# Decoder layer with routed experts: the first layer transposed, its weights fetched a tile at a time, gelu with the b1 column as bias

## The diff under test

w1 no longer lies in SBUF. The host lays it out as one block of 128 rows for each expert, with the four b1 columns of the expert behind its 512 columns (and one block of zeros for tiles past the end), and SyncE fetches the block of a tile's expert beside its rows, into one of six slots; the length of a list is made a power of two so that the expert is found from the row by division. TensorE's first layer now has the w1 piece as the stationary operand and the turned rows as the moving one, so the hidden tile comes out with its 512 units on the partitions, in four pieces of 128 tokens. ScalarE applies gelu to each piece with the b1 column as bias and writes `hT` directly. Gone are the b1 matmul, the four turns, `hg`, and VectorE's copy of 512 columns. ScalarE also copies the tile's ids into `tnew`, which VectorE did, and waits for `ids_kept` before it; the row copy of t+1 now stands ahead of the gelu of t. The second layer's result alternates between two PSUM banks.

```diff
-CAP = TOK + P
+CAP = 2 * TOK
+WROW = FF + FC
...
-        w1s = sb("w1s", [P, NE * FF]); w2s = sb("w2s", [P, NE * FC * P])
+        w2s = sb("w2s", [P, NE * FC * P])
...
-        xr = sb("xr", [P, NX, ROW]); xrT = sb("xrT", [P, GT, P])
-
-        hg = sb("hg", [P, GT, FF]); hT = sb("hT", [P, GT, FF])
+        xr = sb("xr", [P, NX, ROW]); w1t = sb("w1t", [P, NX, WROW]); xrT = sb("xrT", [P, GT, P])
+
+        hT = sb("hT", [P, GT, FF])
...
-            sp.dma_start(bf[:, 0, :], b12).then_inc(S["bias_in"], 16)
-            sp.dma_start(w1s[:, :], w1).then_inc(S["experts_in"], 16)
+            sp.dma_start(bf[:, 0, :], b2).then_inc(S["bias_in"], 16)
             sp.dma_start(w2s[:, :], w2).then_inc(S["experts_in"], 16)
...
                     sp.dma_start(xr[:, slot, :], lists[bass.ds(at, P), :]).then_inc(rows_in[slot], 16)
+                    row = at // CAP * P
+                    sp.dma_start(w1t[:, slot, :], w1b[bass.ds(row, P), :]).then_inc(w1_in[slot], 16)
...
-                        e = pe.value_load(tab[0:1, 1, bass.ds(t, 1)], min_val=0, max_val=NE - 1)
-                        experts[s] = e
+                        slot = par * GT + s
+                        pe.wait_ge(w1_in[slot], 16 * (k + 1))
                         if not whole or t >= GT:
                             at_least(pe, S["gelu"], t - GT + 1)
-                        mm(ps[:, 1 + s, :], ones3[:, :], bias[:, bass.ds(e * FF, FF)], start=True, stop=False)
                         pe.wait_ge(S["rowT_copied"], t + 1)
-                        mm(ps[:, 1 + s, :], xrT[:, s, :], w1s[:, bass.ds(e * FF, FF)],
-                           start=False, stop=True).then_inc(S["hidden"], 1)
+                        for c in range(FC):
+                            last = mm(ps[:, 1 + s, c * P:(c + 1) * P], w1t[:, slot, c * P:(c + 1) * P],
+                                      xrT[:, s, :], start=True, stop=True)
+                        last.then_inc(S["hidden"], 1)
                     if not whole or t + 1 < NT:
                         if s < 2:
                             turn_rows(t + 1, k, par * GT + s + 1)
                         else:
                             turn_rows(t + 1, k if par == 0 else k + 1, (1 - par) * GT)
-                    if not whole or (1 <= t < NT + 1):
-                        sb_ = (s - 1) % GT
-                        pe.wait_ge(S["gelu"], t)
-                        if not whole or t - 1 >= GT:
-                            at_least(pe, S["hidT_copied"], t - GT)
-                        for c in range(FC):
-                            last = tr(ps[:, 4 + sb_, c * P:(c + 1) * P], hg[:, sb_, c * P:(c + 1) * P], ident)
-                        last.then_inc(S["hidT"], 1)
                     if not whole or (2 <= t < NT + 2):
+
                         sc = (s - 2) % GT
-                        if sc not in experts:
-                            experts[sc] = pe.value_load(tab[0:1, 1, bass.ds(t - 2, 1)], min_val=0, max_val=NE - 1)
-                        e = experts[sc]
-                        if not whole or t > 2:
-                            at_least(pe, S["res_ready"], t - 2)
-                        mm(Y, ones3[:, :], bias[:, bass.ds(e * P + NE * FF, P)], start=True, stop=False)
-                        pe.wait_ge(S["hidT_copied"], t - 1)
+                        e = pe.value_load(tab[0:1, 1, bass.ds(t - 2, 1)], min_val=0, max_val=NE - 1)
+                        Y = ps[:, 4 + (par * GT + s) % 2, 0:P]
+                        if not whole or t > 3:
+                            at_least(pe, S["res_ready"], t - 3)
+                        mm(Y, ones3[:, :], bias[:, bass.ds(e * P, P)], start=True, stop=False)
+                        pe.wait_ge(S["gelu"], t - 1)
...
+            def copy_rows(t, n, s, slot):
 
                 act.wait_ge(S["rowT"], t + 1)
                 if not isinstance(t, int) or t >= GT:
                     at_least(act, S["hidden"], t - GT + 1)
+                if not isinstance(t, int) or t >= NX:
+                    at_least(act, S["ids_kept"], n - 1)
+                A(tnew[:, slot:slot + 1], xr[:, slot, P + 1:ROW], ACT.Identity)
                 A(xrT[:, s, :], ps[:, 0, 0:P], ACT.Identity).then_inc(S["rowT_copied"], 1)
 
-            copy_rows(0, 0)
+            copy_rows(0, 0, 0, 0)
 
             def group(n, k, par):
                 whole = isinstance(n, int)
                 for s in range(GT):
                     t = n * GT + s
+                    if not whole or t + 1 < NT:
+                        copy_rows(t + 1, n + (s + 1) // GT, (s + 1) % GT, (par * GT + s + 1) % NX)
                     if not whole or t < NT:
+
+                        slot = par * GT + s
                         act.wait_ge(S["hidden"], t + 1)
                         if not whole or t >= GT:
-                            at_least(act, S["hidT"], t - GT + 1)
-                        A(hg[:, s, :], ps[:, 1 + s, :], ACT.Gelu).then_inc(S["gelu"], 1)
-                    if not whole or t + 1 < NT:
-                        copy_rows(t + 1, (s + 1) % GT)
+                            at_least(act, S["y_ready"], t - GT + 1)
+                        for c in range(FC):
+                            last = A(hT[:, s, c * P:(c + 1) * P], ps[:, 1 + s, c * P:(c + 1) * P], ACT.Gelu,
+                                     bias=w1t[:, slot, FF + c:FF + c + 1])
+                        last.then_inc(S["gelu"], 1)
...
-                    if not whole or 1 <= t < NT + 1:
-                        sb_ = (s - 1) % GT
-                        dve.wait_ge(S["hidT"], t)
-                        if not whole or t - 1 >= GT:
-                            at_least(dve, S["y_ready"], t - GT)
-                        V.tensor_copy(hT[:, sb_, :], ps[:, 4 + sb_, :]).then_inc(S["hidT_copied"], 1)
                     if not whole or 2 <= t < NT + 2:
 
                         slot = (par * GT + s - 2) % NX
                         dve.wait_ge(S["y_ready"], t - 1)
                         if not whole or t - 2 >= NX:
                             at_least(dve, S["out_ready"], t - 2 - NX + 1)
-                        V.tensor_copy(tnew[:, slot:slot + 1], xr[:, slot, P + 1:ROW])
-                        V.scalar_tensor_tensor(rsd[:, slot, :], ps[:, 7, 0:P], xr[:, slot, P:P + 1],
+                        V.scalar_tensor_tensor(rsd[:, slot, :], ps[:, 4 + slot % 2, 0:P], xr[:, slot, P:P + 1],
                                                xr[:, slot, 0:P], ALU.mult, ALU.add).then_inc(S["res_ready"], 1)
                         dve.wait_ge(S["res_ready"], t - 1)
                         link(V.bn_stats(st3[:, slot, :], rsd[:, slot, :]))
@@ -1043,7 +1037,7 @@
                         if not whole or n >= 3:
                             for slot in range(lo, lo + GT):
                                 dve.wait_ge(final_out[slot], 16 * (k if par == 1 else k - 1))
-                        link(V.tensor_copy(tix[:, lo:lo + GT], tnew[:, lo:lo + GT]))
+                        V.tensor_copy(tix[:, lo:lo + GT], tnew[:, lo:lo + GT]).then_inc(S["ids_kept"], 1)
```

The host's side, and what else follows (the bias is 8 x 128 instead of 8 x 640 elements):

```diff
-        "w1": c(w1.transpose(1, 0, 2).reshape(P, NE * FF)),
+        "w1b": c(np.concatenate([np.concatenate([w1, b1.reshape(NE, FC, P).transpose(0, 2, 1)], 2).reshape(NE * P, WROW),
+                                 np.zeros((P, WROW), np.float32)], 0)),
-        "b12": c(np.concatenate([np.asarray(L0_ffn_b1).reshape(-1), np.asarray(L0_ffn_b2).reshape(-1)]).reshape(P, -1)),
+        "b2": c(np.asarray(L0_ffn_b2).reshape(P, NE)),
```

More of the change, by code:

```diff
@@ L80, in decoder_program @@
 def decoder_program(nc, x_t, x_tok, ctx_t, wz_t, wx_t, wdt_t, small, a_log, wout_t, wqkvo_t,
-                    wred_t, wg, w1, w2, b12, consts, out):
+                    wred_t, wg, w1b, w2, b2, consts, out):
     ctx = ExitStack()
@@ L90, in decoder_program @@
         lists = nc.dram_tensor("expert_lists", [(NE + 1) * CAP, ROW], F32, kind="Internal").ap()
-        bias_parts = nc.dram_tensor("bias_parts", [3, NE * (FF + P)], BF16, kind="Internal").ap()
+        bias_parts = nc.dram_tensor("bias_parts", [3, NE * P], BF16, kind="Internal").ap()
         ps = ctx.enter_context(nc.psum_tensor("ps", [P, 8, 512], F32))
@@ L146, in decoder_program @@
         ge = sb("ge", [1, 2, NT * NE]); tab = sb("tab", [1, 2, NT], I32); pad_at = sb("pad_at", [1, NE], I32)
-        BW = NE * (FF + P) // P
+        BW = NE
         bf = sb("bf", [P, 3, BW]); bp = sb("bp", [P, 3, BW], BF16)
-        bias = sb("bias", [P, NE * (FF + P)], BF16)
+        bias = sb("bias", [P, NE * P], BF16)
         NX = 2 * GT
-        xr = sb("xr", [P, NX, ROW]); xrT = sb("xrT", [P, GT, P])
-        hg = sb("hg", [P, GT, FF]); hT = sb("hT", [P, GT, FF])
+        xr = sb("xr", [P, NX, ROW]); w1t = sb("w1t", [P, NX, WROW]); xrT = sb("xrT", [P, GT, P])
+        hT = sb("hT", [P, GT, FF])
         rsd = sb("rsd", [P, NX, P]); ot = sb("ot", [P, NX, P])
@@ L170, in decoder_program @@
             "gate_exp onehot pos_ready idx_ready pads_out pad_ready counts table_ready "
```

(18 more changed lines are left out.)

## What the kernel has to compute

```python
red = x @ w_red
wg_n = wg / jnp.maximum(jnp.linalg.norm(wg, axis=1, keepdims=True), 0.0001)
logits = red @ wg_n.T
gates = jax.nn.softmax(logits, axis=1)
idx = jnp.argmax(gates, axis=1)                       # one expert for each token
scores = jnp.take_along_axis(gates, idx[:, None], axis=1)
h = jax.nn.gelu(jnp.einsum('td,edf->etf', x, w1) + b1[:, None, :], approximate=False)
y = jnp.einsum('etf,efd->etd', h, w2) + b2[:, None, :]
out = jnp.take_along_axis(y, idx[None, :, None], axis=0)[0] * scores
# and then layernorm(x + out); w1 is 8 x 128 x 512, w2 8 x 512 x 128
```

## Baseline

| what | value |
|---|---|
| time, median of three runs | 398.54 us |
| the profiled execution: its time, its span | 398.5 us, 396.6 us |
| busy share of the span: PE, DVE, ACT, POOL | 78%, 70%, 43%, 55% |
| expert stage: first turn of rows, last second-layer matmul starts | 268.57 us, 376.86 us |
| busy of 10 us in 350 to 360: PE, DVE, ACT, POOL | 9.95, 6.67, 3.71, 5.62 us |
| granted clock there, DMA rate | 1.00, 42 GB/s |
| row load (65 KB) and a 256 KB load of `xt`, issue to landing | 1.8 us, 3.4 us |
| gelu 128x512, row copy 128x128, output 128x128 on ACT | 597, 272, 490 ns |

### One profiled run, no edit

The page is one execution under the profiler, slowest core; times in us unless marked ns, Lnnn a source line. Parts: engine busy times, 40 slices in busy tenths (PEclk is TensorE's granted clock), DMA queues, the critical chain, the costliest instruction groups (busy, mean ns, idle before and its releaser), DMA issues. The chain is left out here.

```text
span 396.6 us, 7454 instructions
## 1 busy us (share of the span) xinstructions
PE 311.2 (78%) x2306; PEld 224.4 (57%) x2320; DVE 277.5 (70%) x720; ACT 170.6 (43%) x321; POOL 217.5 (55%) x168
## 2 busy tenths in 40 slices
PE   2305489999999999989999975307999999999910
PEld 2104256668766777747776744204777777778700
DVE  2896169888899898998998997331656666566610
ACT  1300356467664767637647331203344434444410
POOL 6502317859388888778866675440033454435561
PEclk9999799999999999999999996557999999999975
DMA  6920120201102021010000000021011111111000
GB/s 195 414 86 23 37 81 0 80 1 23 60 2 92 16 74 34 2 33 23 2 27 2 29 0 29 27 86 37 23 45 50 42 46 51 50 42 42 30 25 0
DMA packets 14629, 19.43 MB, mean 49 GB/s; under 512 B 3425, under 2 KB 9973, under 8 KB 14339
## 3 DMA queue, kind: packets, MB, share of 16 engines
q1 hardware_dynamic: 11622, 14.46, 11.7%
q0 software_dynamic: 2400, 4.30, 3.4%
q10 hardware_dynamic: 576, 0.27, 0.2%
HBM read 14.16 MB, written 5.32 MB: 49 GB/s over the span
## 5 line engine op out<-in xcount | busy, mean ns | idle before, releaser
L1075 POOL TENSOR_TENSOR E<-E,re 128x1024 f32<-128x1024 f32 x31 | 72.7, 2357 | 10.3 <-DVE re L853 10.3
L390 PE MATMUL ps<-E,cst 128*128 128x128 f32 x512 | 64.3, 279 | 5.0 <-ACT E L564 5.0
L390 PEld LDWEIGHTS ps<-E,cst 128*128 128x128 f32 x512 | 59.6, 192 | 10.7 <-ACT E L564 8.4
L1027 DVE COPY hT<-ps 128x512 f32<-128x512 f32 x39 | 27.0, 692 | 35.1 <-PE ps L528 33.4
L708 ACT ACTIVATE hg<-ps 128x512 f32<-128x512 f32 x39 | 23.3, 597 | 60.7 <-PE ps L515 60.7
L564 ACT ACTIVATE E<-E 128x1024 f32<-128x1024 f32 x32 | 33.8, 1056 | 33.4 <-DVE E L843 33.4
L1157 POOL DMA_INDIRECT out<-ot,tix x39 | 38.9, 998 | 12.8 <-issue 10.4
L1146 POOL TENSOR_TENSOR rs<-ve,mh 128x3 f32<-128x3 f32 x13 | 11.5, 882 | 62.8 <-DVE ve L818 62.8
L515 PE MATMUL ps<-w1s,xrT 128*128 x78 | 41.7, 617 | 2.2 <-ACT xrT L696 1.4
L540 PE MATMUL ps<-w2s,hT 128*128 x312 | 43.4, 282 | 0.0
L835 DVE TENSOR_REDUCE mx<-ps 128x128 f32<-128x1024 f32 x32 | 38.3, 1196 | 2.3 <-PE ps L381 2.3
(11 more groups left out here) (179 smaller groups left out, 558.5 us busy)
## 6 DMA issues: line engine op xcount, KB each, us to landing
xr<-expert_lists SPq DMA_DIRECT2D x39, 65.0 KB, 1.8
xt<-in_x_t SPq DMA_DIRECT2D x8, 256.0 KB, 3.4
xk<-in_x_tok SPq DMA_DIRECT2D x8, 256.0 KB, 3.6
ct_in<-in_ctx_t SPq DMA_DIRECT2D x8, 256.0 KB, 3.0
w1s<-in_w SPq DMA_DIRECT2D x1, 2048.0 KB, 9.9
w2s<-in_w SPq DMA_DIRECT2D x1, 2048.0 KB, 14.7
out<-ot,tix POOLq DMA_INDIRECT x39, 2.3
expert_lists<-x,idx POOLq DMA_INDIRECT x32, 2.4
```

What stands on the lines that cost most here:

```text
L390: last = mm(ps[:, 2 * (j % 2), 0:P], ident, E[:, j, h, :], start=(h == 0), stop=(h == H - 1))
L1075: G.tensor_tensor(E[:, j, :, :], E[:, j, :, :], re[:, j % 2, :].unsqueeze(1).to_broadcast([P, H, P]), ALU.mult).then_inc(S["attn_ready"], 1)
```

## A guess before measuring

TensorE was taken to set the expert stage's pace, 2.62 us a tile falling to about 2.07. After the ids wait, 39 tiles save 0.45 us each, 17.5; the first fetch costs 1: 398.5 - 16.5 = 382 us, range 376.5 to 388.

## Measured

Faster: a run takes 3.4% less time than it did.

The changed kernel takes 386.63 us (median of four runs, 385.61 to 387.99), the kernel before on the same chip 400.34 us; the ratio is 0.966 with a 95% interval of 0.9581 to 0.9739. Run again beside a further experiment it took 387.13 us, ratio 0.9657 (0.9607 to 0.9707). The profiled execution took 387.99 us with a span of 385.8 us, so it is the slowest of the four, while the profiled one of before (398.5 us, span 396.6 us) is among the fastest of its kernel. The two spans are 10.8 us apart, the medians 13.7.

A forecast was written before the change was run, and what follows sets the result against it.

The forecast's parts named there:

- TensorE's step: Expert stage: without the four turns and b1 matmul TensorE needs about 2.07 us a tile, 0.55 less than 2.62.
- the first layer in the form of the second: TensorE, expert stage: four matmuls like the second layer's take 0.95 us in place of 0.86, giving back 0.09.
- four gelus: ScalarE, expert stage: four gelus of 128 columns take about 1.0 us; with copies and output 1.7 a tile, under TensorE's 2.07.
- The wait for the kept ids: Row copy of a group's first tile waits until ids are kept: 0.35 us a group, 0.1 a tile.
- The fetch of w1: Expert stage: fetching 264 KB a tile costs 1 us at the start and is hidden afterwards, six slots deep.

## Looking back

### Why the prediction was right

**The main cause.** The forecast was 382 us and the measured time 386.63. The kernel became faster because TensorE, which sets the pace of the expert stage, no longer turns the hidden tile four times and no longer forms b1: its step for a tile fell from 2.62 to 2.00 us. With the four turns alone put back, to no use, the step rose to 2.44 us and the kernel took 396.83 us, against 386.63 and 387.13 us in the two measurements of the changed kernel. With VectorE's pass of 512 columns put back the kernel took 385.9 us, so taking that pass off VectorE was worth nothing by itself. The b1 matmul was not put back by itself; its share is read from the timeline: 2.62 less 0.44 for the turns and 0.21 for b1, plus 0.03 for the first layer in four pieces, is 2.00. The second PSUM bank for y was not tested either; before the change TensorE waited 0.8 us in all for the first one to come free between us 310 and 385, so it can't be worth much.

**TensorE's step.** The prediction worked out 2.07 us: 0.43 for the turns and 0.21 for the b1 matmul away, 0.09 more for the first layer in the form of the second. The turns took 0.44 us when put back. The first layer in four pieces took 0.89 us and not 0.95, 0.03 more than the 0.86 of before; this term was sized too large by 0.06, and the step is 2.00 us.

**ScalarE.** It was said not to take over, with about 1.0 us for four gelus and 1.7 us for a tile. Four gelus of 128 columns show 1.14 us together with a mean of 374 ns, so they start every 0.255 us ((1.14 - 0.374) / 3) and three starts and one full duration are the 1.14. ScalarE is busy for 7.93 of 10 us (window 300 to 310), which at the 2.23 us of the mean step is 1.8 us a tile, near the forecast's 1.7, and inside a group TensorE does not wait for it. The Trainium skill, "ScalarE: Activation LUTs", section "What ACT_TABLE_LOAD costs", gives about 280 ns plus 0.833 ns a column for an activation with a bias column and an overlap of about 93 ns between neighbours, which makes an estimate of 387 ns and a start every 294 ns. The duration is close to the trace's 374 ns, but the trace's neighbours overlap by 119 ns (374 less 255), and the trace decides.

**The wait for the kept ids.** The prediction put 0.35 us a group on the new wait of ScalarE's row copy for the ids that VectorE takes over, since TensorE would want the rows 2.07 us after a second layer's end and get them after 2.4. In the changed kernel it could have gone on after 1.84 us and went on after 2.23. The step where a group begins is 2.43 to 2.63 us in most groups, once 2.82, about 0.55 us over the 2.00. Not all of that is the wait: with the ids copied by VectorE as before, and no such wait, seven of these eleven steps fell to 2.00 us and the 34 steps from the fifth turn of rows to the last took 72.68 us, 3.2 us less than the 75.92 of the changed kernel. That is 0.3 us a group, close to what the prediction had. The rest of the lengthening, here and in six further steps of 2.19 to 2.37 us, goes in part with gaps that the profile puts on TensorE's own issue; it was not taken apart. On the whole the 34 steps saved 15.7 us, 0.46 each, where the prediction had 0.45. That the two agree so well is in part luck: the first layer was 0.06 us shorter than forecast and TensorE's own gaps were not in the sum, but before the change the steps also averaged 2.70 and not 2.62, with single ones up to 0.5 us longer.

**The fetch of w1.** Hidden once the stage runs, as said: without it the 34 steps take 76.21 us and with it 75.92. The six slots give less lead than the prediction's "six slots deep" suggests, because a slot comes free only with the residual of its old tile: the block of the seventh tile was issued at 284.81 us and used at 289.27. With the ids back on VectorE, and so shorter steps, TensorE waited for a block once.

**The start of the stage.** This is the term that was too small. The prediction had 1 us for the first fetch and the full saving of 0.45 us for each of the first four tiles, together 0.8 us less than before. Measured, the first four steps took 1.8 us more than before, 11.63 against 9.86, so the start missed by 2.6 us. The first block came 0.54 us late, less than the 1 us allowed. But even without any fetch the four steps took 9.50 us, 0.4 less than before where the full saving would be 1.8, and the remaining 1.6 us of the changed kernel go with a granted clock that stayed low longer. The prediction summed all of it at the full clock. TensorE begins the stage at a granted clock of 0.50 (1.2 GHz) in every kernel: the clock had fallen 20 us or more before the first turn of the rows, and for the last 10.7 us TensorE had no work (16.3 us in the variant with the early blocks). Before the change it was back at 1.00 (2.4 GHz) after 4.1 us. In the changed kernel, both times, and in the three variants with the same fetches that only moved ids, turns or VectorE's pass, it came back after 10.3 to 10.5 us; without the fetch after 4.6 us. The variant whose first blocks came early, so that TensorE did not wait for them, stayed low for 12.5 us, so neither that wait nor the traffic of the first blocks is shown to be the cause. What is common to the slow starts was not settled; two profiles with an early return are few, and the moment may be partly chance. The Trainium skill, "TensorE: Matmul & The Clock Gate", section "What's actually happening", says that the moment of the return depends on where in a free-running window the first matmul lands, and gives 500 ns either way for it. The early and the late returns here lie over 5 us apart, so that alone does not account for them.

**The front.** The prediction left out the part before the expert stage, and here the changed profile lost time: its first turn comes 3.56 us later. The change touches only small setup there, and the profile of the kernel with VectorE's pass put back, which has the same front, has its first turn at 268.90 us, against 268.57 before the change. The difference is where the granted clock falls. Windows of us 50 to 60 and 170 to 180, before the change:

```profile
50.00:60.00 10.00, 8.81 (x50) 0.96 0.26 80
170.00:180.00 10.00, 8.75 (x87) 1.00 0.16 47
```

and in the changed kernel:

```profile
50.00:60.00 10.00, 9.26 (x38) 0.81 0.27 79
170.00:180.00 10.00, 8.71 (x66) 0.83 0.10 33
```

These windows lose 0.4 us of full clock before the change (10 us at 0.96) and 3.6 us in the changed kernel (10 us at 0.81 and 10 us at 0.83), which is most of the 3.56 us. Why the clock fell there is open. One attention exponential stands at 179.24 us before the change, at 179.18 in the kernel with the pass put back, and at 182.61 and 182.85 in the two profiles of the changed kernel. Such shifts may be what spreads the executions of one kernel; the kernel before ran between 398.12 and 402.51 us.

**The sum.** The prediction took off 16.5 us, and the two profiled spans differ by 10.8. Of the 5.7 us between them, 3.6 are the front and 2.6 the start of the stage; the 34 steps gave back 0.4. The median lies 4.6 us above the forecast. Of that, 1.8 us is the base, since beside the changed kernel the kernel before took 400.34 us and not 398.54, and 2.8 us is a smaller fall: 13.7 us, and 13.2 when it was measured again. The start accounts for most of this, if the other executions start as the profiled ones do; the clock in the front and the spread make the rest, and the runs do not separate these for the medians.

### What to carry to other kernels

Where the starts on TensorE leave no gap, count its records for a tile: a product formed already transposed saves the turns (0.44 us here), the bias as a column of the activation saves a matmul (0.21 us), and splitting 512 moving columns into four float32 pieces of 128 cost next to nothing (0.03 us). A pass that disappears on an engine with idle time, off the path that sets the pace, was no gain here; leave it out of the sum. Small copies moved to another engine bring their waits along: one id column and the wait before it cost 3.2 us in 34 tiles, since they sat ahead of the row copy that TensorE waits for. And ask at which granted clock a stage begins: a sum at full clock missed 2.6 us in the first four steps here.

### What the runs showed of the hardware that was not expected

- On SyncE, loads whose addresses are read from a table follow one another after 1.17 us for the w1 blocks (266.04 to 271.87 us for five steps, with the blocks fetched early) and 1.1 us for the row loads before the change, though the record of the issue itself shows 0.33 us. In the changed kernel, where rows and block of a tile share one read of the table, the pair goes out every 1.66 us at the start, not far under the 2.00 us of TensorE. Putting six blocks "early" on a queue that also has the urgent loads made the kernel 6.5 us slower.
- The granted clock returned to 1.00 after 4.1 and 4.6 us of the stage in two profiles, after 10.3 to 10.5 us in five and after 12.5 us in one. Without the fetch, TensorE's records for the first two tiles were like those of the changed kernel but for the 0.54 us of the first block; the late return goes with about 1.6 us in the first four steps.
- 171 GB/s beside the computation (us 300 to 310, against 48 before the change) lengthened the row loads only from 1.8 to 2.0 us and the output scatters from 2.3 to 2.7 us (medians of issue to landing), and TensorE's steps not at all.
